# Second group's loads as contiguous halves behind a wait on the third gather of A, and 34 warm-up matmuls for 46

## The chip, the cores and the metric

The kernel runs on the 8 cores of one Trainium2 chip. The metric is the device time in microseconds of the slowest core, as a median over executions. Each core works alone on its share; nothing is exchanged between cores.

## The reference

`x` has 32 sequences of 128 rows and 2048 columns, in fp32. Each sequence has its own adapter, and the result adds a plain linear layer, its bias and a low-rank product of rank 16 to `x`:

```python
result = jnp.einsum('bsd,od->bso', x, base_weight) + base_bias
A = lora_A_w[adapter_ids]
Bw = lora_B_w[adapter_ids]
h = jnp.einsum('bsd,brd->bsr', x, A)
lora_out = jnp.einsum('bsr,bor->bso', h, Bw)
x = x + (result + lora_out)
```

## The kernel before

Four cores share the rows and two the columns: each core computes 1024 rows by 1024 columns over 2048 of depth. It multiplies as 2 x 2 blocks of 512 in Strassen's manner (Winograd's form), with seven products P1, P2, P5, P4, P6, P7, P3, each 512 x 512 over a depth of 1024. A product has two groups (`q` = 0, 1) of four 128-deep steps (`k`), and a group has four row tiles (units). There are 14 groups and 56 units. The fp32 operands are split in two fp32r parts each: ScalarE (ACT) copies `raw_X` to `x_hi` and `raw_Y` to `w_hi` (lines 388 and 392), VectorE (DVE) subtracts to get `x_lo` and `w_lo` (lines 483 and 488), and TensorE (PE) adds three products for each step, hi*hi, hi*lo and lo*hi. The rows of A are gathered by GpSimd (POOL, line 333) into `a_raw`, four gathers of 128 KB ahead of P1 (sequences 0 to 3) and four later. Their two parts stand as extra columns beside `w_hi` (lines 405 on ACT and 497 on DVE), so `h` comes out of the same matmuls. B is gathered at line 344.

**What sets the order at the start.** All plain loads are issued by SyncE (SP) on one queue, in the order of the program: the adapter numbers `ids`, then eight slices of 256 KB (the first group of P1, X and Y for each `k`, `load_first`, line 274), then four halves of 512 KB (the second group of P1, `load_halves`, line 270), a small mask, and then blocks of 1 MB (line 262): X2 q0, Y2 q0, X2 q1, Y2 q1, Y3 q0, X3 q0, X1 q0 (the second load into X1), Y3 q1, X3 q1, X1 q1, and so on. GpSimd issues the four gathers of A as soon as `ids` has landed. It then waits for the last halves of X1 and Y1 to land, and issues two gathers of B and the four other gathers of A.

**PE.** 46 warm-up matmuls on zeros (line 830, count `WARM`) run while the first slices come. `first_group` then takes for each `k` the half of the columns that needs no A (48 matmuls in all), waits for A's columns (`a_lo_done`, 2), and takes the other half (48 matmuls). `second_group` follows (96 matmuls), and then all groups in order, each unit 24 matmuls. P2's first group needs Y2 q0 with a diagonal added by DVE (line 530) ahead of its `w_hi`. From P2 come the first values of `h`; they are turned by a PE matmul (line 709), which waits for `h_cols` from DVE (line 563). DVE's order is a fixed list of what is done at each unit (`SUMS_IN` for the sums of Strassen's form). The sums S1 (line 520), which need X1 q0, stand in that list just ahead of the first `h` values: on DVE, `S1` for both halves, `x_lo` for P5, then lines 547 to 563 for `h`.

Of the kernel before, what the change touches and what calls it, by code (L numbers as in the profile page):

```python
# [31 lines left out]
P = 128  # L32
# [12 lines left out]
HALF = ROWS // 2  # L45
# [9 lines left out]
WIDE = AC + SUB + AC  # L55
BANK = 512
TURN_AT = WIDE
WARM = 46
DMA = 16


# [27 lines left out]
LOADS = {"X1": [("x", 0, 0), ("x", 1, 0), ("x", 0, 1)], "X2": [("x", 0, 1), ("x", 0, 0)], "X3": [("x", 1, 1)],  # L89
         "Y1": [("w", 0, 0), ("w", 1, 1)], "Y2": [("w", 1, 0), ("w", 0, 0)], "Y3": [("w", 0, 1)]}  # L90
# [20 lines left out]
def group_of(product, q):  # L111
    return PRODUCTS.index(product) * GROUPS_OF + q


def split_by(g, h):

    return 2 * h + 2 if g == 0 else GC + 2 * (g - 1) + h + 1


def summed_by(name, q, h=1):  # L120
    return SUMS.index((name, q, h)) + 1
# [25 lines left out]
    return PRODUCTS[n // RT // GROUPS_OF]  # L147


def lora_kernel(nc, xT, wT, first_slices, a_rows, b_rows, ids, row_mask, out):  # L150
    f32, f32r, i32 = mybir.dt.float32, mybir.dt.float32r, mybir.dt.int32
    COPY = mybir.ActivationFunctionType.Copy
    ctx = ExitStack()
    with ctx:
        def sb(name, shape, dt):
            return ctx.enter_context(nc.sbuf_tensor(name, shape, dt))

        def sem(name):
            return ctx.enter_context(nc.semaphore(name))

        raw = {name: sb(f"raw_{name}", [P, GROUPS_OF, GC, HALF], f32) for name in LOADS}
# [28 lines left out]
        half_in = {(name, h): sem(f"half_in_{name}_{h}") for name in ("X1", "Y1") for h in range(2)}  # L190
# [3 lines left out]
        a_in = [sem(f"a_in{seq}") for seq in range(TILES)]  # L194
# [62 lines left out]
        @block.sync  # L257
        def _(sp):
            def load(name, q, nth):
                which, i, j = LOADS[name][nth]  # L260
                what = (xT if which == "x" else wT)[i, j, q]
                sp.dma_start(raw[name][:, q], what).then_inc(raw_in[name, q], DMA)  # L262

            def load_halves(names, q, nth):
                for h in range(2):
                    for name in names:
                        which, i, j = LOADS[name][nth]
                        k = slice(2 * h, 2 * h + 2)
                        what = (xT if which == "x" else wT)[i, j, q, :, k]
                        sp.dma_start(raw[name][:, q, k], what).then_inc(half_in[name, h], DMA)  # L270

            def load_first(k):
                for n, name in enumerate(("X1", "Y1")):
                    sp.dma_start(raw[name][:, 0, k], first_slices[k, n]).then_inc(first_in[name, k], DMA)  # L274

            def store_last(c):
                rows, b = slice(HALF - P, HALF), (RT + len(OUTS)) % STAGES
                cols = slice(HALF + c * SUB, HALF + (c + 1) * SUB)
                sp.dma_start(out[rows, cols], stage[:, b, c * SUB:(c + 1) * SUB]).then_inc(stage_out[b], DMA)

            def store(o, i, j, r):
                rows = slice(i * HALF + r * P, i * HALF + (r + 1) * P)
                sp.dma_start(out[rows, j * HALF:(j + 1) * HALF], stage[:, o % STAGES]).then_inc(stage_out[o % STAGES], DMA)

            sp.dma_start(ids_sb[:], ids).then_inc(ids_in, DMA)
            for k in range(GC):
                load_first(k)

            load_halves(("X1", "Y1"), 1, 0)
            sp.dma_start(mask_sb[:], row_mask).then_inc(mask_in, DMA)  # L290
            for q in range(GROUPS_OF):
                load("X2", q, 0)
                load("Y2", q, 0)
            for q in range(GROUPS_OF):
                load("Y3", q, 0)
                load("X3", q, 0)

                sp.wait_ge(x_lo_done, split_by(group_of("P1", q), 1))
                load("X1", q, 1)
            for q in range(GROUPS_OF):  # L300

                sp.wait_ge(sums_done, summed_by("T1", q))
                load("Y1", q, 1)

                sp.wait_ge(x_lo_done, split_by(group_of("P2", q), 1))
                load("X2", q, 1)
            for r in range(RT):
                sp.wait_ge(c11_staged, r + 1)
                store(r, 0, 0, r)
            for q in range(GROUPS_OF):  # L310

                sp.wait_ge(sums_done, summed_by("S2", q))
                load("X1", q, 2)

                sp.wait_ge(w_lo_done, split_by(group_of("P4", q), 1))
                load("Y2", q, 1)
            for n, (name, r) in enumerate(OUTS):
                sp.wait_ge(staged, n + 1)
                store(RT + n, int(name[1]) - 1, int(name[2]) - 1, r)
            for c in range(2):  # L320
                sp.wait_ge(staged, len(OUTS) + c + 1)
                store_last(c)
            for b in range(STAGES):

                stores = (RT + len(OUTS) + 1) // STAGES + (b == (RT + len(OUTS)) % STAGES)
                sp.wait_ge(stage_out[b], DMA * stores)
# [337 lines left out]
        def _(pe):  # L664
# [163 lines left out]
            pe.wait_ge(warm_cleared, 1)  # L828
            for _ in range(WARM):
                nc.tensor.matmul(acc[:, 7, 0:2 * P], h_stack[:, 0], h_stack[:, 0:2], start=True, stop=True)  # L830
# [12 lines left out]
def build_program(shapes):  # L843
    nc = bass.Bass("TRN2", target_bir_lowering=False, dynamic_dma_scratch_size=4096)
    ins = [nc.dram_tensor(name, shape, mybir.dt.from_np(dt), kind="ExternalInput").ap()
           for name, (shape, dt) in shapes.items() if name not in ("b0", "b1")]
    b_rows = [nc.dram_tensor(name, *[shapes[name][0], mybir.dt.float32], kind="ExternalInput").ap()
              for name in ("b0", "b1")]
    out = nc.dram_tensor("out", (ROWS, COLS), mybir.dt.float32, kind="ExternalOutput").ap()
    xT, wT, first_slices, a_rows, ids, row_mask = ins  # L850
    lora_kernel(nc, xT, wT, first_slices, a_rows, b_rows, ids, row_mask, out)
    return nc


# [59 lines left out]
```

## Time and profile before

| | us |
|---|---|
| Median of 3 runs (lowest to highest) | 187.31 (186.77 to 188.29) |
| The profiled execution's own time | 187.13 |
| Its span on the slowest core (core 0) | 185.6 |
| Spans of the 8 cores | 180.2 to 185.6 |
| PE busy in the span | 174.9 (94%) |
| DVE, ACT busy | 134.3 (72%), 75.9 (41%) |
| HBM read, written | 26.23 MB, 4.19 MB |

The profile is one execution on the slowest core. Times within it count from the span's start. The profiled time is the span and 1.5 us around it. A row of waits says how long an engine stood idle just before an instruction and what released it. A row of DMA issues gives the time from the issue to the landing of all its bytes.

### The profile page before, as it was taken

The numbers are of one execution on the slowest core, as the hardware profiler recorded it, in microseconds if no ns is written. First come the engines' busy times: TensorE is split into PE (matmuls) and PEld (weight loads), VectorE is DVE, ScalarE is ACT, GpSimd is POOL, SyncE is SP. The second block draws the span as 40 slices with busy tenths as digits, with TensorE's granted clock in tenths as the row PEclk, the third lists the DMA queues.
The fourth block names the chain that finished last, engine by engine and source line by source line (L and its number), as shares of the span: only waits on it lengthen the run. The fifth ranks groups of instructions, "written<-read, shape, count | busy, mean of one in ns | idle before, by whom it ended". The sixth has DMA issues, their size and how long they took to land.

```text
span 185.6 us, 3310 instructions; the slowest of 8 cores (180.2 to 185.6 us)
## 1 busy us (share of the span) xinstructions
PE 174.9 (94%) x1159; PEld 162.8 (88%) x1159; DVE 134.3 (72%) x190; ACT 75.9 (41%) x110; POOL 20.9 (11%) x25
## 2 busy tenths in 40 slices
PE   6994699999995999999999999999999999999994
PEld 6993699999995999999999999888888888889883
DVE  1371652553879999999999695799999789994121
ACT  3450824263707357095540704818243170640000
POOL 1820058200013000000700000000050000000000
PEclk9999789999999999999999999999999999999999
DMA  5999889999999729800110994000011002431113
GB/s 68 264 274 200 310 290 326 317 342 345 321 332 343 312 72 316 337 4 2 57 60 0 293 422 194 0 0 0 5 62 51 0 12 101 170 117 57 55 60 113
DMA packets 8095, 30.63 MB, mean 165 GB/s; under 512 B 1296, under 2 KB 1552, under 8 KB 5776
## 3 DMA queue, kind: packets, MB, share of 16 engines
q1 hardware_dynamic: 7056, 27.29, 44.0%
q0 software_dynamic: 1024, 3.15, 5.7%
q8 instruction: 9, 0.15, 0.3%
q14 instruction: 6, 0.05, 0.1%
HBM read 26.23 MB, written 4.19 MB: 164 GB/s over the span
## 4 chain that ended last, share of the span: by engine, by line
PE 66%; DMA 21%; SPq 8%; issue 1%; DVE 1%; ACT 1%; DVEq 0%; ACTq 0%
DMA raw_X<-xT 21%; PE acc L702 11%; PE acc L704 11%; PE acc L703 11%; PE acc L670 10%; PE acc L682 9%; PE acc L674 9%; SPq L262 4%; SPq L274 2%; SPq L270 2%; PE acc L720 1%; PE acc L697 1%; PE acc L694 1%; PE acc L695 1%; PE acc L723 1%
## 5 line engine op out<-in xcount | busy, mean ns | idle before, releaser
L670 PE MATMUL acc<-w_hi,x_hi 128*128 128x256 f32 (+1 forms) x256 | 72.9, 292 | 4.4 <-DVE w_hi L497 4.2
L682 PE MATMUL acc<-w_hi,x_lo 128*128 128x256 f32 (+1 forms) x256 | 71.5, 287 | 0.0
L674 PE MATMUL acc<-w_lo,x_hi 128*128 128x256 f32 x256 | 70.5, 283 | 0.0
L670 PEld LDWEIGHTS acc<-w_hi,x_hi 128*128 128x128 f32 x256 | 48.2, 192 | 4.7 <-issue 4.7
L388 ACT ACTIVATE x_hi<-raw_X 128x1024 fp32r<-128x1024 f32 (+1 forms) x30 | 29.8, 999 | 51.6 <-PE acc L704 25.0
L682 PEld LDWEIGHTS acc<-w_hi,x_lo 128*128 128x128 f32 x256 | 48.0, 191 | 0.0
L674 PEld LDWEIGHTS acc<-w_lo,x_hi 128*128 128x128 f32 x256 | 48.0, 191 | 0.0
L483 DVE TENSOR_TENSOR x_lo<-raw_X,x_hi 128x1024 fp32r<-128x1024 f32 (+1 forms) x30 | 34.5, 1155 | 17.4 <-ACT x_hi L388 17.3
L488 DVE TENSOR_TENSOR w_lo<-raw_Y,w_hi 128x1024 fp32r<-128x1024 f32 (+1 forms) x30 | 34.6, 1156 | 8.6 <-ACT w_hi L392 6.1
L702 PE MATMUL acc<-w_hi,x_hi 128*128 128x512 f32 x88 | 34.7, 394 | 0.0
L704 PE MATMUL acc<-w_hi,x_lo 128*128 128x512 f32 x88 | 34.5, 392 | 0.0
L392 ACT ACTIVATE w_hi<-raw_Y 128x1024 fp32r<-128x1024 f32 (+1 forms) x30 | 29.7, 995 | 11.2 <-DMA raw_Y<-wT 3.9
L703 PE MATMUL acc<-w_lo,x_hi 128*128 128x512 f32 x88 | 34.2, 389 | 0.0
L344 POOL DMA_INDIRECT b_raw<-b,rows_sb x8 | 10.4, 1305 | 111.2 <-DVE b_stack L569 95.7
L520 DVE TENSOR_TENSOR raw_X<-raw_X 128x1024 f32<-128x1024 f32 x16 | 19.0, 1222 | 1.2 <-DMA raw_X<-xT 1.2
L704 PEld LDWEIGHTS acc<-w_hi,x_lo 128*128 128x128 f32 x88 | 16.5, 187 | 3.9
L703 PEld LDWEIGHTS acc<-w_lo,x_hi 128*128 128x128 f32 x88 | 16.5, 188 | 3.5
L702 PEld LDWEIGHTS acc<-w_hi,x_hi 128*128 128x128 f32 x88 | 16.5, 188 | 3.4
L520 DVE TENSOR_TENSOR raw_Y<-raw_Y 128x1024 f32<-128x1024 f32 x16 | 18.9, 1222 | 0.1
L587 DVE TENSOR_TENSOR stage<-acc,v 128x512 f32<-128x512 f32 x11 | 7.5, 690 | 9.6 <-PE acc L704 9.6
L830 PE MATMUL acc<-h_stack 128*128 128x256 f32 x46 | 8.4, 365 | 1.6 <-DVE h_stack L599 1.6
L830 PEld LDWEIGHTS acc<-h_stack 128*128 128x128 f32 x46 | 8.2, 276 | 1.6 <-issue 1.6
(48 smaller groups left out, 97.2 us busy)
## 6 DMA issues: line engine op xcount, KB each, us to landing
raw_X<-xT SPq DMA_DIRECT2D x10, 1024.0 KB, 33.7
raw_Y<-wT SPq DMA_DIRECT2D x8, 1024.0 KB, 25.0
out<-stage SPq DMA_DIRECT2D x15, 256.0 KB, 2.4
raw_X<-first_slices SPq DMA_DIRECT2D x4, 256.0 KB, 5.4
raw_Y<-first_slices SPq DMA_DIRECT2D x4, 256.0 KB, 7.2
raw_X<-xT SPq DMA_DIRECT2D x2, 512.0 KB, 13.3
raw_Y<-wT SPq DMA_DIRECT2D x2, 512.0 KB, 14.6
out<-stage SPq DMA_DIRECT2D x2, 128.0 KB, 1.8
```

Source lines behind the costliest of these rows:

```text
L388: nc.scalar.activation(x_hi[:, g % 2, k:k + n], what, COPY).then_inc(x_hi_done, 1)
L392: nc.scalar.activation(w_hi[:, g % 2, k:k + n, :, AC:AC + SUB], halves(what), COPY).then_inc(w_hi_done, 1)
L483: nc.vector.tensor_tensor(x_lo[:, at[0], at[1]], what, x_hi[:, at[0], at[1]], ALU.subtract).then_inc(x_lo_done, 1)
L488: nc.vector.tensor_tensor(halves(w_lo[:, g % 2, k:k + n]), halves(what), w_hi[:, g % 2, k:k + n, :, AC:AC + SUB], ALU.subtract).then_inc(w ...
L520: nc.vector.tensor_tensor(raw[to][:, q, k], raw[one][:, q, k], raw[two][:, q, k], op).then_inc(sums_done, 1)
L670: nc.tensor.matmul(acc[:, 2 * r + c, n], x_hi[:, g % 2, k, r * P:(r + 1) * P], w_hi[:, g % 2, k, c, n], start=first, stop=False, skip_grou ...
L674: nc.tensor.matmul(acc[:, 2 * r + c, AC:AC + SUB], x_hi[:, g % 2, k, r * P:(r + 1) * P], w_lo[:, g % 2, k, c * SUB:(c + 1) * SUB], start=F ...
L682: return nc.tensor.matmul(acc[:, 2 * r + c, n], x_lo[:, g % 2, k, r * P:(r + 1) * P], w_hi[:, g % 2, k, c, n], start=False, stop=last, ski ...
L702: nc.tensor.matmul(acc[:, bank], hi, w, start=first, stop=False, skip_group_check=True)
L703: nc.tensor.matmul(acc[:, bank], hi, w_lo[:, g % 2, k], start=False, stop=False, skip_group_check=True)
L704: return nc.tensor.matmul(acc[:, bank], lo, w, start=False, stop=last, skip_group_check=True)
L830: nc.tensor.matmul(acc[:, 7, 0:2 * P], h_stack[:, 0], h_stack[:, 0:2], start=True, stop=True)
```

## The change

The four half loads of P1's second group are read from a new input, `second_halves`, in which each half of X and of Y is one contiguous block of 512 KB; before, each was every other 4 KB of a 1 MB block of `xT` or `wT`. The bytes that one partition gets, 4 KB, and their place in SBUF are the same. Ahead of the first of the four, SP now waits until the third gather of A (`a_in[2]`) has landed. `WARM` goes from 46 to 34. The host lays out the new array.

```diff
-WARM = 46
+WARM = 34
...
-            def load_halves(names, q, nth):
-                for h in range(2):
-                    for name in names:
-                        which, i, j = LOADS[name][nth]
-                        k = slice(2 * h, 2 * h + 2)
-                        what = (xT if which == "x" else wT)[i, j, q, :, k]
-                        sp.dma_start(raw[name][:, q, k], what).then_inc(half_in[name, h], DMA)
+            def load_second(h):
+                for n, name in enumerate(("X1", "Y1")):
+                    sp.dma_start(raw[name][:, 1, 2 * h:2 * h + 2], second_halves[h, n]).then_inc(half_in[name, h], DMA)
...
-            load_halves(("X1", "Y1"), 1, 0)
+            sp.wait_ge(a_in[2], DMA)
+            for h in range(2):
+                load_second(h)
             sp.dma_start(mask_sb[:], row_mask).then_inc(mask_in, DMA)
...
+            "second_halves": laid(np.stack([xT[0, 0, 1], wT[0, 0, 1]]).reshape(2, P, 2, 2, HALF).transpose(2, 0, 1, 3, 4)),
```

On SP, from the last slices of the first group to the first blocks of 1 MB, the order before is this:

```order
L274 DMA raw_X<-first_slices 128x512
L274 DMA raw_Y<-first_slices 128x512
L270 DMA raw_X<-xT 128x1024
L270 DMA raw_Y<-wT 128x1024
L270 DMA raw_X<-xT 128x1024
L270 DMA raw_Y<-wT 128x1024
L290 DMA mask_sb<-row_mask 128x1
L262 DMA raw_X<-xT 128x2048
L262 DMA raw_Y<-wT 128x2048
```

The same place on SP after the change, with the semaphore that an instruction waits for in brackets:

```order
L270 DMA raw_X<-first_slices 128x512
L270 DMA raw_Y<-first_slices 128x512
L266 DMA raw_X<-second_halves 128x1024 [waits a_in2]
L266 DMA raw_Y<-second_halves 128x1024
L266 DMA raw_X<-second_halves 128x1024
L266 DMA raw_Y<-second_halves 128x1024
L288 DMA mask_sb<-row_mask 128x1
L262 DMA raw_X<-xT 128x2048
L262 DMA raw_Y<-wT 128x2048
```

No load changes its place; the four halves have another source, and everything from the first of them on stands behind the wait.

On PE the program begins before the change with these rows (the warm-up, then the first slice's matmuls):

```order
L663 UNCONDITIONAL_BRANCH
L830 MATMUL acc<-h_stack 128x256 x46
L670 MATMUL acc<-w_hi,x_hi 128x256 x4
L682 MATMUL acc<-w_hi,x_lo 128x256 x4
L674 MATMUL acc<-w_lo,x_hi 128x256 x4
```

After it, the same place reads:

```order
L661 UNCONDITIONAL_BRANCH
L828 MATMUL acc<-h_stack 128x256 x34
L668 MATMUL acc<-w_hi,x_hi 128x256 x4
L680 MATMUL acc<-w_hi,x_lo 128x256 x4
L672 MATMUL acc<-w_lo,x_hi 128x256 x4
```

Only the count of the first group of matmuls differs; line numbers move by two. The orders of the other engines are unchanged.

## Rows read from the trace of the kernel before

**Rows 1.** Waits of PE, core 0: us in total, times, longest.
```profile
PE acc L670 <- DVE w_hi L497: 4.2, 1, 4.2
PE acc L709 <- DVE h_cols L563: 2.0, 1, 2.0
```

**Rows 2.** Timeline of ACT, core 0: start, us, instruction [idle before, releaser].
```profile
13.71 0.63 ACT L392 ACTIVATE w_hi<-raw_Y 128x512 fp32r<-128x512 f32 x1 [0.61 <-DMA raw_Y<-first_slices]
...
19.29 0.51 ACT L405 ACTIVATE w_hi<-a_raw 128x128 fp32r<-128x128 f32 x2 [4.95 <-DMA a_raw<-a_rows,rows_sb]
```

**Rows 3.** A stretch of core 0 after PE's idle time: PE busy, granted clock, DMA.
```profile
21.30:24.70 3.40, 3.40 (x18) 0.50 0.76 241
```

**Rows 4.** The chain that ended last, core 0: start, us, what.
```profile
16.48 38.68 DMA raw_X<-xT
55.33 1.24 DVE raw_X L520
...
60.02 0.30 PE acc L709
```

**Rows 5.** Waits of PE, core 6.
```profile
PE acc L709 <- DVE h_cols L563: 0.8, 1, 0.8
```

**Rows 6.** Timeline of DVE, core 0, ahead of P2's first group.
```profile
34.82 0.90 DVE L530 TENSOR_TENSOR raw_Y<-raw_Y,eye_raw 128x128 f32<-128x128 f32 x4 [1.05 <-DMA raw_Y<-wT]
...
37.69 1.23 DVE L488 TENSOR_TENSOR w_lo<-raw_Y,w_hi 128x1024 fp32r<-128x1024 f32 x1 [1.56 <-ACT w_hi L392]
```

**Rows 7.** Timeline of PE, core 2, where P2's first group begins.
```profile
39.83 0.37 PE L670 MATMUL acc<-w_hi,x_hi 128*128 128x288 f32 x1 [0.47 <-DVE w_lo L488]
```

**Rows 8.** Stretches of core 0: engines busy, PEclk, DMA share, GB/s last.
```profile
9.00:12.00 3.00, 3.00 (x28) 3.00 (x27) 2.73 (x5) 1.84 (x3) 1.32 (x4) 1.00 1.06 327
12.00:15.00 3.00, 2.80 (x24) 2.63 (x23) 1.39 (x3) 1.27 (x2) 0.00 (x0) 1.00 1.03 182
15.00:18.00 3.00, 1.14 (x10) 0.94 (x8) 0.14 (x1) 0.00 (x0) 0.00 (x0) 1.00 0.97 202
18.00:21.00 3.00, 0.66 (x5) 0.69 (x6) 0.64 (x3) 1.71 (x5) 0.00 (x0) 1.00 0.91 350
...
30.00:36.00 6.00, 6.00 (x52) 6.00 (x51) 3.54 (x8) 2.41 (x4) 2.93 (x2) 1.00 0.99 326
```

**Rows 9.** DMA queue of the gathers, core 0, 9 to 12 us: packets, MB, share.
```profile
q0 software_dynamic: 89, 0.27, 33.8%
```

**Rows 10.** DMA issues, core 0, four single ones: size, us from issue to landing.
```profile
raw_X<-first_slices SPq DMA_DIRECT2D x1, 256.0 KB, 2.8
...
a_raw<-a_rows,rows_sb POOLq DMA_INDIRECT x1, 7.2
...
a_raw<-a_rows,rows_sb POOLq DMA_INDIRECT x1, 9.5
...
raw_Y<-wT SPq DMA_DIRECT2D x1, 512.0 KB, 15.9
```

**Rows 11.** Timeline of core 0: when those four were issued.
```profile
1.50 0.42 SPq L274 DMA_DIRECT2D raw_X<-first_slices  x1
...
4.38 1.10 POOL L333 DMA_INDIRECT a_raw<-a_rows,rows_sb  x1 [0.87 <-POOL rows_sb L352]
...
7.04 0.95 POOL L333 DMA_INDIRECT a_raw<-a_rows,rows_sb  x1 [0.30 <-issue]
...
8.27 0.49 SPq L270 DMA_DIRECT2D raw_Y<-wT  x1
```

**Rows 12.** Stretches of core 0 as the first load starts, columns as in rows 8.
```profile
1.60:3.00 1.40, 1.40 (x6) 1.40 (x7) 0.22 (x3) 1.39 (x2) 0.05 (x1) 1.00 0.26 45
3.00:4.00 1.00, 1.00 (x7) 1.00 (x6) 0.00 (x0) 0.03 (x1) 0.37 (x2) 1.00 2.06 250
```

**Rows 13.** Timeline of PE, core 0: last part of the warm-up and the first slice.
```profile
7.82 2.19 PE L830 MATMUL acc<-h_stack 128*128 128x256 f32 x17
9.85 0.64 PE L670 MATMUL acc<-w_hi,x_hi 128*128 128x256 f32 x4
```

More of the change, by code:

```diff
@@ L147, in product_of, with lora_kernel @@
     return PRODUCTS[n // RT // GROUPS_OF]
-def lora_kernel(nc, xT, wT, first_slices, a_rows, b_rows, ids, row_mask, out):
+def lora_kernel(nc, xT, wT, first_slices, second_halves, a_rows, b_rows, ids, row_mask, out):
     f32, f32r, i32 = mybir.dt.float32, mybir.dt.float32r, mybir.dt.int32
@@ L849, in build_program @@
     out = nc.dram_tensor("out", (ROWS, COLS), mybir.dt.float32, kind="ExternalOutput").ap()
-    xT, wT, first_slices, a_rows, ids, row_mask = ins
-    lora_kernel(nc, xT, wT, first_slices, a_rows, b_rows, ids, row_mask, out)
+    xT, wT, first_slices, second_halves, a_rows, ids, row_mask = ins
+    lora_kernel(nc, xT, wT, first_slices, second_halves, a_rows, b_rows, ids, row_mask, out)
     return nc
```

## The prediction

> **What bounds the kernel now.** I read the waits of PE first, then the timeline and the chain of waits, then the DMA by stretches.
>
> PE is busy 94% of the span, so what can be gained lies in its idle times. On the slowest core, core 0, there are two that matter [rows 1]: 4.2 us at 16 us, and 2.0 us at 58 us. The first is the wait for A's columns. The last slice of X and Y is converted at 13.71 to 14.34, but ACT can convert A only at 19.29, when the gathers have landed [rows 2]. Then the clock falls: from 21.3 to 24.7 us it is 0.50, the lower of TensorE's two levels (1.2 GHz) [rows 3]. 3.4 us at half speed are 1.7 us lost. So the late gathers cost PE 4.2 + 1.7 = 5.9 us on this core.
>
> That is not what the kernel would gain without them, since the second idle time says who is the bound behind. The chain of waits runs through a load of X (X1 q0) that lands at 16.48 + 38.68 = 55.2 us; DVE makes the sum S1 from it at 55.33, and PE starts the turn of `h` at 60.02 [rows 4]. That turn comes 60.02 - 55.33 = 4.7 us after the landing whatever PE did before. PE was there at 58.0, waited 2.0 us, and had it been there 5.9 us sooner it would have waited 7.9 us. Core 6, the second slowest, also waits there, 0.8 us [rows 5]. P2's first group is nearly as tight: Y2 q0 lands at about 34.8 and DVE ends the `w_lo` that this group needs at 37.69 + 1.23 = 38.9 us [rows 6], 4.1 us after the landing; PE comes to it at about 58.0 - 18.0 = 40.0 us: six units of 24 matmuls and six more, 150, lie between there and the turn, at 0.12 us each (51 in 6.0 us [rows 8]). So core 0 has about 1 us of slack there, and core 2 already waits 0.47 us for that `w_lo` [rows 7]. **From 30 to 60 us the kernel goes by the stream of loads on SP's queue,** whose pace in 30 to 36 us is 326 GB/s with the DMA engines busy 0.99 of the time [rows 8]. The time of the changed kernel is that of before, plus or minus what the stream is shifted.
>
> **The change, part by part.**
>
> *34 warm-up matmuls for 46.* The last 17 take 2.19 us, 0.13 us each [rows 13], so 12 fewer end the warm-up 1.5 us sooner, at 8.4 instead of 9.9 us. Nothing follows: PE has the operands of the last slice only after 14.3 us [rows 2], and waits for A behind that. Worth 0. If the clock were still at its lower level for the first group, its 48 matmuls would take twice 0.12 us, 5.8 us more, and PE would reach A's half at 16 + 4 = 20 us or less (the first three slices have slack between them) against 16 us. That is 4 us of a PE that is some 5 us ahead by then, so it is covered by the stream too.
>
> *A lands sooner.* In front of A stand, at 12 us, half loads that now aren't there. In 9 to 12 us DMA moved 327 GB/s [rows 8], and 0.27 MB of the gathers' 4 x 128 KB = 0.52 MB [rows 9]; 0.25 MB are left. The slices end at about that time, as the last is in use at 13.71 [rows 2]. Alone, at 327 GB/s, 0.25 MB take 0.8 us. I take the third gather as landed at 12.9 us and the fourth at 13.4. Bounds: the first landed at 4.38 + 7.2 = 11.6 and the third before the change at 7.04 + 9.5 = 16.5 [rows 10, 11], so the gate opens between 12.0 and 16.5; the low end is nearer, since what slowed the third is mostly the halves. A's columns are then ready at about 15.5, before PE ends the 48 matmuls without A at 16.1. The 4.2 us are gone and the clock has no reason to fall at 21. PE comes to P2 at 40.0 - 5.9 = 34.1 us.
>
> *The loads behind the gate.* SP's queue holds nothing but its eight slices until 12.9 us, and all later loads (the halves, the mask, every 1 MB block) stand behind the wait; so do the gathers of B and the four others of A, which GpSimd issues when the last half has landed. How long until data flow again? The first slice was issued at 1.50; until 3.0 us the rate was 45 GB/s and from 3.0 to 4.0 250 GB/s [rows 11, 12]: 1.4 us. So data flow from 14.3 us, after 1.7 us of nearly empty DMA engines.
>
> *What the stream gets back.* From 12 to 18 us, when halves and gathers ran together, the DMA moved only 182 and 202 GB/s, though the engines were busy; from 18 to 21, with the halves alone, 350 [rows 8]. If the slow pace comes of the two together, it is gone. Bytes from 12 to 21 us, before: 3 x (182 + 202 + 350) = 2.20 MB. After: 0.25 MB of A, and (21 - 14.3) x 340 = 2.28 MB, sum 2.53 MB. The stream is 0.33 MB ahead, at 326 GB/s **1.0 us**. The last half would land at about 21.5 us (before: 8.27 + 15.9 = 24.2 [rows 10, 11]).
>
> The Trainium skill ("DMA: Bandwidth & Descriptors", section "Latency and other measured facts") gives about 0.6 us to the first byte of a load issued by SP; by that figure the hole is 0.8 us shorter than my 1.4 us makes it, and the sum would be a stream 1.8 us ahead, 185.3 us, an estimate by that page. The row of this trace is the one for the same thing, so 1.4 us stays.
>
> *Contiguous halves.* A partition's piece is 4 KB before and after; only its distance to the next in HBM changes, 8 to 4 KB. The 350 GB/s from 18 to 21 us were read with the old distance [rows 8], so I give it nothing; at most it is the whole cure of the slow pace, which the sum has already.
>
> **The sum.** Removed: 5.9 us of PE before 25 us. Taken back: a new wait for Y2 q0's `w_lo` at 38.9 - 1.0 = 37.9, that is 3.8 us, perhaps with a clock that falls again (1.7 us), and the turn at 60.02 - 1.0 = 59.0, which PE reaches at 37.9 + 18.0 = 55.9, or 57.6 with the clock; either is early enough. What stays is the stream's 1.0 us: 187.13 (profiled, span 185.6) - 1.0 = 186.1. The median shown is 0.2 us above the profiled time; I say **186.2 us**.
>
> **The rivals.**
>
> *The stream comes forward by more* (chance 0.28). The gate opens at 12.0 and data flow at 13.4: 7.6 x 350 + 250 KB = 2.9 MB, 0.7 MB ahead, 2.2 us: 184.9 us. At 380 GB/s it is 184.2. For it: between 9 and 12 the slices and gathers together made 327 GB/s, so gathers as such don't slow the DMA. Against: all three numbers must be at their good end.
>
> *The gap costs more than the slow pace did* (0.14). The halves may be slow by themselves after a pause, at about 190 GB/s for six us whatever runs beside them. Then 12 to 21 us carries 0.25 + 6 x 0.19 + 0.7 x 0.35 = 1.64 MB, 0.56 MB behind, 1.7 us: 188.8. A gate that opens at 16.5 gives, at good pace, 0.25 + 3.1 x 0.35 = 1.34 MB, 0.86 MB behind, 2.6 us: 189.8. It decides from a gate at about 13.9 us on: there the empty time and what is won are even. The cores that now have slack end slower too then, since the stream carries all.
>
> *Nothing is to be seen* (0.12). Hole and recovered pace cancel, within 0.3 us: 187.1.
>
> *The stream isn't the bound* (0.04). If the stall of 5.9 us were simply gone: 187.1 - 5.9 = 181.2. The chain speaks against it on cores 0 and 6.
>
> **How the numbers follow.** The likeliest case, a stream ahead by 0.3 to 1.6 us, has 0.42 and gives 185.5 to 186.8. A measurement of this kernel tells about 1% from no change, 185.4 and 189.2 around 187.3. Faster by over 1%: 0.28 + 0.04 = 0.32. Slower by over 1%: 0.11 of the 0.14 of the gap. Within: 0.42 + 0.12 + 0.03 = 0.57. The range for 8 in 10 leaves out the unbounded PE case and the worst gate: 184.3 to 188.8.
>
> **What would show each step.** The wait of PE for `w_hi` of line 497 is gone or under 0.5 us; ACT converts A at 14.5 to 15; the clock stays at 1.00 from 20 to 25 us. A new wait of PE for `w_lo` at 34 to 38 us, about 4 us, and a wait for `h_cols` of 1 to 3 us at 56 to 59 us on core 0. SP issues the first half at 12.9 us; DMA pace over 300 GB/s from 15 to 21; the last half lands at 21.5, X1 q0 at 54.2. If X1 q0 lands at 52 the first rival holds; if at 57 the second. If the wait at P2 is missing though PE comes at 34 us, my reading of the stream as the bound is wrong.

## The result, and the profile after

The changed kernel takes 190.34 us (median of 4 executions, 190.12 to 190.44), the kernel before 187.2 us (186.77 to 188.29) beside it on the same chip. The ratio is 1.0157, with a 95% interval of [1.0113, 1.0202]: it is slower, and lies above the range of the prediction. Some executions of any kernel are over 1.5% longer than its fastest, often on one die alone; these are left out everywhere, which leaves only two or three for some of the experiments.

The profiled execution took 190.34 us itself; its slowest core is core 2 with 188.8 us (before: core 0, 185.6). From the page of core 2, the busy times and the granted clock in 40 slices of 4.7 us:

```profile
PE 174.6 (92%) x1147; PEld 161.6 (86%) x1147; DVE 134.5 (71%) x190; ACT 75.8 (40%) x110; POOL 21.5 (11%) x25
...
PEclk9999999999998599999999999999999999999999
```

PE has the same work as before (174.9 us then), in 3.2 us more. On this core the clock doesn't fall at 21 us any more, as it did in [rows 3]; it falls in the 13th and 14th slice, 56.6 to 66.1 us. (On cores 3 and 6 it also falls earlier, for 3.4 us from 23.9 and from 25.0 us.)

The spans of cores of the changed kernel, with the mean granted clock:

```profile
core 0: 182.8 us, clock 0.991
...
core 2: 188.8 us, clock 0.982
core 3: 187.9 us, clock 0.973
...
core 6: 186.1 us, clock 0.989
...
```

Core 6 has the shortest span of the other seven; before, all eight had 180.2 to 185.6. Core 0 alone is shorter than it was.

The start, on the timeline of ACT, core 2 (start, us, instruction, and in brackets the idle time before it):

```profile
13.29 0.63 ACT L390 ACTIVATE w_hi<-raw_Y 128x512 fp32r<-128x512 f32 x1 [0.73 <-DMA raw_Y<-first_slices]
13.84 0.51 ACT L403 ACTIVATE w_hi<-a_raw 128x128 fp32r<-128x128 f32 x2
16.83 1.06 ACT L386 ACTIVATE x_hi<-raw_X 128x1024 fp32r<-128x1024 f32 x1 [2.48 <-DMA raw_X<-second_halves]
...
24.98 1.06 ACT L390 ACTIVATE w_hi<-raw_Y 128x1024 fp32r<-128x1024 f32 x1 [1.77 <-DMA raw_Y<-second_halves]
```

A is converted at 13.84 us instead of 19.29 [rows 2]. That part does what it should. The last half of Y is there at 24.98 us.

The waits of PE on core 2 (us in total, times, longest), the counterpart of [rows 1]:

```profile
PE acc L707 <- DVE h_cols L561: 4.6, 1, 4.6
PE acc L668 <- ACT w_hi L390: 1.9, 3, 0.8
PE acc L668 <- DVE w_lo L486: 1.9, 2, 1.4
...
PE acc L668 <- ACT v L422: 1.6, 1, 1.6
```

The 4.2 us for A's `w_hi` are gone. The wait for `h_cols`, at the turn, is 4.6 us instead of 2.0. Six shorter waits stand in front of it, 5.4 us in all. Those for `w_hi` are at the first slices, up to 14 us. The others are in P2, as the timelines of PE and DVE show:

```profile
35.29 0.37 PE L668 MATMUL acc<-w_hi,x_hi 128*128 128x288 f32 x1 [1.60 <-ACT v L422]
48.56 0.37 PE L668 MATMUL acc<-w_hi,x_hi 128*128 128x288 f32 x1 [1.37 <-DVE w_lo L486]
...
33.81 2.36 DVE L486 TENSOR_TENSOR w_lo<-raw_Y,w_hi 128x1024 fp32r<-128x1024 f32 x2 [1.55 <-ACT w_hi L390]
```

P2's first group begins at 35.29; 48.56 us is in its second group.

The pace of the loads, by stretches of core 2 (us; PE, PEld, DVE, ACT and POOL busy with their counts; granted clock; DMA share; GB/s), beside [rows 8]:

```profile
9.00:12.00 3.00, 2.19 (x19) 2.02 (x18) 1.85 (x3) 1.85 (x4) 2.35 (x4) 1.00 1.07 320
12.00:15.00 3.00, 2.21 (x19) 2.03 (x18) 1.89 (x5) 1.62 (x4) 0.00 (x0) 1.00 0.42 101
15.00:18.00 3.00, 3.00 (x27) 3.00 (x26) 0.13 (x2) 1.17 (x3) 0.00 (x0) 1.00 1.08 329
18.00:21.00 3.00, 3.00 (x26) 3.00 (x26) 2.25 (x4) 1.35 (x3) 0.00 (x0) 1.00 0.87 168
...
60.00:66.00 6.00, 5.37 (x24) 5.40 (x25) 5.41 (x18) 1.72 (x3) 0.00 (x0) 0.50 0.88 318
```

Between 12 and 21 us there are 3 x (101 + 329 + 168) = 1.79 MB, where before there were 2.20 MB. From 60 to 66 us the granted clock is 0.50.

The same view in half microseconds shows the hole itself:

```profile
12.00:13.00 1.00, 1.00 (x11) 1.00 (x9) 0.56 (x2) 0.56 (x1) 0.00 (x0) 1.00 0.57 172
13.00:13.50 0.50, 0.27 (x3) 0.07 (x1) 0.35 (x1) 0.21 (x1) 0.00 (x0) 1.00 0.25 98
13.50:14.00 0.50, 0.00 (x0) 0.00 (x0) 0.00 (x0) 0.50 (x2) 0.00 (x0) 1.00 0.00 0
14.00:14.50 0.50, 0.43 (x3) 0.46 (x4) 0.47 (x1) 0.35 (x2) 0.00 (x0) 1.00 0.27 25
14.50:15.00 0.50, 0.50 (x7) 0.50 (x6) 0.50 (x3) 0.00 (x0) 0.00 (x0) 1.00 0.83 139
15.00:15.50 0.50, 0.50 (x7) 0.50 (x6) 0.12 (x1) 0.00 (x0) 0.00 (x0) 1.00 0.86 352
```

The DMA engines run dry not only behind the gate but from 12 us on, while the last slice (landed at 13.2 us) and the last gathers come in at 172 and 98 GB/s.

And the chain that ended last, core 2 (start, us, what), to be read beside [rows 4]:

```profile
7.13 6.30 DMA a_raw<-a_rows,rows_sb
13.52 0.33 SPq L266
...
19.82 35.97 DMA raw_X<-xT
55.95 1.23 DVE raw_X L518
57.27 1.07 ACT x_hi L386
...
60.31 0.19 DVE h_cols L561
60.63 0.44 PE acc L707
```

It now runs through the third gather of A, which lands at 7.13 + 6.30 = 13.4 us, then SP's first half at 13.52, and X1 q0, which lands at 19.82 + 35.97 = 55.8 us. The turn stands at 60.63.

**Where the 3.2 us are.** Before, the slowest core turned `h` at 60.02 us and had 185.6 - 60.02 = 125.6 us behind it. After, the turn is at 60.63 and 188.8 - 60.63 = 128.2 us lie behind. So, from slowest core to slowest core, 0.6 us came ahead of the turn, and **2.6 us behind it, where nothing was changed**. On the cores:

| core | turn before | behind it | turn after | wait there | behind it |
|---|---|---|---|---|---|
| 0 | 60.02 | 125.6 | 55.73 | 2.0 | 127.1 |
| 1 | 54.67 | 125.5 | 60.84 | 4.5 | 127.8 |
| 2 | 58.11 | 125.5 | 60.63 | 4.6 | 128.2 |
| 3 | 58.54 | 125.5 | 60.23 | 5.0 | 127.7 |
| 6 | 58.96 | 126.0 | 60.53 | 3.0 | 125.6 |

(Cores 4, 5 and 7 are like 1 to 3: waits of 3.8 to 5.2, 127.1 to 128.2 us behind.) On all cores but 6, what is behind takes 1.2 to 2.7 us more, and there the clock is 0.50 for 3.4 or 6.8 us around the turn.

The slowest cores hide a part of the first half. In the kernel before, core 0 had the latest X1 q0 of all, landed at 55.2 us, against 48.0 to 54.1 on the others. Over the eight cores, X1 q0 lands at 52.1 us before and 54.9 after, and the turn comes at 58.2 and 59.8: in the mean **1.6 us were lost ahead of the turn and 1.7 behind it**. And before, only cores 0 and 6 waited for `h_cols`; on the other six it was ready 0.8 to 2.5 us before PE came. After, all eight wait, 2.0 to 5.2 us.

### The profile page after: what moved, and what is told of

It is laid out like the page before. It is cut to its first block, busy times and chain, and to the rows that moved or that the text cites. A ratio compares the mean times of both kernels' runs of the same rounds, so it can differ in the third digit from the quotient of the medians.

```text
span 188.8 us, 3287 instructions; the slowest of 8 cores (182.8 to 188.8 us)
## 1 busy us (share of the span) xinstructions
PE 174.6 (92%) x1147; PEld 161.6 (86%) x1147; DVE 134.5 (71%) x190; ACT 75.8 (40%) x110; POOL 21.5 (11%) x25
## 4 chain that ended last, share of the span: by engine, by line
PE 66%; DMA 23%; SPq 3%; issue 2%; POOL 1%; DVE 1%; ACT 1%; DVEq 0%; POOLq 0%; ACTq 0%
DMA raw_X<-xT 19%; PE acc L700 11%; PE acc L702 11%; PE acc L701 11%; PE acc L668 10%; PE acc L680 10%; PE acc L672 9%; DMA a_raw<-a_rows,rows_sb 3%; SPq L262 2%; PE acc L718 1%; POOL a_raw L331 1%; PE acc L695 1%; PE acc L692 1%; PE acc L693 1%; DMA ids_sb<-ids 1%
## 5 line engine op out<-in xcount | busy, mean ns | idle before, releaser
L668 PE MATMUL acc<-w_hi,x_hi 128*128 128x256 f32 (+1 forms) x256 | 73.7, 296 | 5.4 <-ACT w_hi L390 1.9
L668 PEld LDWEIGHTS acc<-w_hi,x_hi 128*128 128x128 f32 x256 | 48.6, 193 | 6.6 <-issue 6.6
L342 POOL DMA_INDIRECT b_raw<-b,rows_sb x8 | 11.0, 1378 | 113.7 <-DVE b_stack L567 98.5
L331 POOL DMA_INDIRECT a_raw<-a_rows,rows_sb x8 | 8.3, 1040 | 3.0 <-issue 2.1
L828 PE MATMUL acc<-h_stack 128*128 128x256 f32 x34 | 5.8, 346 | 1.6 <-DVE h_stack L597 1.6
```

Source lines behind the costliest of these rows:

```text
L342: gp.indirect_dma_start(out=b_raw[:, pair], out_offset=None, in_=b_rows[half], in_offset=bass.IndirectOffsetOnAxis(ap=rows_sb[:, at:at + 1 ...
L668: nc.tensor.matmul(acc[:, 2 * r + c, n], x_hi[:, g % 2, k, r * P:(r + 1) * P], w_hi[:, g % 2, k, c, n], start=first, stop=False, skip_grou ...
```

## The experiments

Three theories stood at the start. **The wait** costs the time: it empties the DMA engines and pushes every later load back. **The contiguous halves** are slow to read, all cores at one region (what my second rival had). **The shorter warm-up** moves PE's clock. Each part alone, and the change with the old warm-up, tells these apart. The first four kernels shared one chip and a kernel before at 187.26 us (7 executions, 186.45 to 188.09).

### Contiguous halves alone

```diff
-            load_halves(("X1", "Y1"), 1, 0)
+            for h in range(2):
+                load_second(h)
```

(with `second_halves` as in the change; 46 warm-up matmuls, no wait)

> The kernel before with one part of the change: the four halves are read from contiguous blocks of 512 KB; no wait on A, 46 warm-up matmuls. Theory 1 (the wait ahead of the halves empties the DMA engines, the stream of loads comes later, and PE, idle for longer at the turn of h, runs at the lower clock behind it): without the wait there is nothing to lose, 186.5 to 188, PE waits about 4 us for A at 16 us, 12 to 18 us at about 190 GB/s as before, no second idle time over 3 us. Theory 2 (contiguous blocks of 512 KB are themselves read more slowly, since the changed kernel shows 168 to 234 GB/s from 18 to 21 us on all cores): 188.5 or more, X1 q0 lands 1.5 us later than in the kernel before on most cores.

185.12 us (3 executions, 184.91 to 185.29), ratio 0.9889 [0.9796, 0.9982]: this part alone is faster, which neither theory had expected. Stretches of core 1 of this kernel:

```profile
12.00:15.00 3.00, 2.48 (x21) 2.31 (x21) 1.81 (x3) 1.26 (x2) 0.00 (x0) 1.00 1.01 309
15.00:18.00 3.00, 0.84 (x8) 0.63 (x6) 0.18 (x1) 0.59 (x3) 0.00 (x0) 1.00 1.00 321
18.00:21.00 3.00, 2.54 (x16) 2.57 (x17) 2.35 (x6) 2.97 (x5) 0.00 (x0) 0.81 1.05 335
21.00:24.00 3.00, 3.00 (x18) 3.00 (x17) 3.00 (x3) 1.37 (x2) 1.49 (x2) 0.62 1.02 344
```

Halves and gathers run together as before, and the pace is 293 to 348 GB/s from 12 to 15 us where it was 182 to 222 on the eight cores. **The slow pace belonged to the old layout, not to the gathers.** PE still waits 1.7 to 2.6 us for A (before 3.0 to 4.8), and on cores 0, 1 and 3 its clock still falls at 18 to 24 us, and yet the kernel is the fastest of all. X1 q0 lands at 46.4 to 47.8 us, on cores 2 and 3 at 52; the turn is at 53.6 to 57.0. Only cores 2 (the slowest, 2.8 us) and 3 wait at the turn; for these two, what PE lost before is paid by nobody, as the prediction had it. The other six come to the turn with `h_cols` ready and end 2 us and more ahead of core 2.

### The wait alone

```diff
+            sp.wait_ge(a_in[2], DMA)
             load_halves(("X1", "Y1"), 1, 0)
```

> The kernel before with the other main part: SP waits for the third gather of A ahead of the four halves, which are read as before, every other 4 KB of a block of 1 MB; 46 warm-up matmuls. Theory 1: 189.5 to 191, a stretch of 12 to 15 us at 80 to 150 GB/s, A converted at about 14 us, PE idle 3.5 us or more at the turn of h at about 56 us, the clock at 0.50 for 6.8 us behind that. Theory 2: 187 to 188, since the strided halves are read at 350 GB/s from 15 us on and the stream loses nothing.

188.45 and 189.88 us in two executions, too few for an interval; the second lies in the range of theory 1, the first between the two. Stretches of core 1:

```profile
12.00:15.00 3.00, 3.00 (x27) 3.00 (x27) 1.95 (x5) 1.26 (x4) 0.00 (x0) 1.00 0.32 64
15.00:18.00 3.00, 3.00 (x27) 3.00 (x25) 0.00 (x0) 0.00 (x0) 0.00 (x0) 1.00 0.76 138
18.00:21.00 3.00, 3.00 (x27) 3.00 (x25) 0.14 (x1) 1.30 (x3) 0.00 (x0) 1.00 0.84 126
```

No gather of A runs from 15 us on, and the old halves still come at 138 and 126 GB/s (all cores: 138 to 210 in 15 to 18 us, where the changed kernel has 238 to 336). That is the cross-check to the first experiment, and the theory that contiguous halves are the slow ones falls.

One part of theory 1 missed here. The waits of core 3, the slowest:

```profile
PE acc L671 <- DVE w_lo L489: 3.9, 1, 3.9
...
PE acc L710 <- DVE h_cols L564: 0.4, 1, 0.4
```

PE's idle time fell at the second group of P1, not at the turn. On all eight cores the wait for `h_cols` is under 2.0 us, 125.5 us lie behind the turn, and the clock falls ahead of it, on six of the cores between 23 and 40 us. So the wait alone costs by the late stream, and the loss of clock behind the turn is not a part of every version.

### 34 warm-up matmuls alone

```diff
-WARM = 46
+WARM = 34
```

> The kernel before with 34 warm-up matmuls for 46 alone. Theory 1: 187 to 187.5, no difference; PE starts the first slice up to 1.5 us sooner and still waits for A at 16 us. A rival, that fewer warm-up matmuls leave PE at its lower clock for the first group and bring more time at that clock later on: 188.5 or more, with a granted clock under 1.00 before 16 us.

186.66 us (7 executions), ratio 0.9973 [0.9932, 1.0014]. No difference is seen; the pace stays at 187 and 183 GB/s in 12 to 18 us. The third theory falls.

### The change with 46 warm-up matmuls

```diff
-WARM = 34
+WARM = 46
```

> The changed kernel with 46 warm-up matmuls again. Theory 1: 190 to 190.6, as the changed kernel; its idle time at the turn and the lower clock behind it are there. The rival on the warm-up: 187.5 to 188.5.

189.02 us (10 executions, 187.99 to 189.46), ratio 1.0091 [1.005, 1.0132]. This is a little faster than the 190 to 190.6 expected, and slower than what the rival on the warm-up gave. Against the first experiment this differs by the wait alone: 189.02 - 185.12 = **3.9 us is the price of the wait** beside contiguous halves, and the two intervals don't touch. It is not one core's affair: the mean span of all eight cores, over the same executions, is 181.3 us without the wait and 184.9 with it. On the slowest cores, the first experiment turned at 56.51 with 127.1 us behind (core 2, wait 2.8), this one at 59.51 with 128.1 behind (core 0, wait 4.5): 3.0 us of stream and 1.0 of clock. Its cores 1, 2 and 4, where PE waited 0.9 to 1.5 us, turned at 55 us and end at 180.4 to 180.7.

The four kernels with 46 warm-up matmuls side by side (median; in brackets what came in from 12 to 21 us, mean of the eight cores of the profiled execution):

| | no wait | wait on the third gather |
|---|---|---|
| old halves | 187.26 us (2.38 MB) | 188.45, 189.88 us (1.43 MB) |
| contiguous halves | 185.12 us (2.91 MB) | 189.02 us (1.81 MB) |

In bytes the two parts nearly add: the wait takes 0.9 or 1.1 MB, the contiguous halves bring 0.4 MB behind it and 0.5 without. In time they don't: the wait costs about 1.9 us with the old halves and 3.9 with the contiguous ones, and behind the wait the contiguous halves gain next to nothing. With the wait, the long waits at the turn and the low clock behind them are there only beside contiguous halves. That fits, but isn't shown to be the whole reason.

### The change again, and without its wait

The next four shared a chip and a kernel before at 187.59 us (13 executions).

> The changed kernel, unchanged, beside its own parts on one chip. Both theories: 189 to 190.5; on most cores X1 q0 lands at 53.5 to 56 us, PE waits 4 to 5 us for h_cols at the turn, and the clock is 0.50 for 3.4 to 6.8 us behind that.

189.72 us (10 executions), ratio 1.0072 [1.003, 1.0114]. Here the change costs 2.1 us, not 3.1 as in the first comparison; it is slower in both, and above the prediction's range in both. In the profiled execution, 190.43 us and so one of the two slowest of the ten, X1 q0 and the turn (59.3 to 60.8) are late on all cores; 128.2 to 128.3 us behind it on four, 127.0 to 127.8 on three, 125.5 on core 2, which had waited 1.6 us only.

```diff
-            sp.wait_ge(a_in[2], DMA)
```

> The changed kernel without the wait of SP ahead of the halves; contiguous halves and 34 warm-up matmuls stay. Theory 1 (all that the change loses, it loses by the wait): 184.5 to 186, as the contiguous halves alone. Rival (warm-up count matters together with the contiguous halves): 187 or more.

184.6 and 186.12 us, again two executions and no interval; 4.4 us below the change at their middle. Turns at 56.0 to 57.8, the pace 300 to 384 GB/s in 12 to 15 us. The price of the wait repeats, as far as two executions tell.

### What the clock behind the turn costs

PE is kept busy through the wait at the turn, by matmuls on the identity into the turn's own columns.

```diff
+FILL = 48
...
+                    if ended(n - 2, "P2") == 0:
+                        for _ in range(FILL):
+                            nc.tensor.matmul(acc[:, 7, TURN_AT:TURN_AT + P], eye[:], eye[:], start=True, stop=True,
+                                             skip_group_check=True)
```

> The changed kernel with 48 more matmuls of 128 columns, of the identity by itself into columns of PSUM that nobody reads, on PE just ahead of the first turn of h, so that PE works through 3 to 5 us in which it would wait for h_cols. The computation is otherwise the same. Theory 1a (of the loss of 3 us, most is the lower clock behind the long wait): 186.5 to 188, PE's own wait for h_cols under 2 us, the clock 1.00 from 57 to 66 us. Rival 1b (the later stream alone is the loss, the clock falls without price since other waits cover it): 189.5 to 190.5 although the clock stays at 1.00.

The expectation says too much: the start flag of these matmuls also resets sums of P2 that stand in the same PSUM bank (row tile 3, second half of the columns), so this kernel changes that part of the output. Its instructions and their lengths are the intended ones. Core 0 of this kernel, timeline of PE:

```profile
55.14 5.47 PE L746 MATMUL acc<-eye 128*128 128x128 f32 x48
60.45 0.28 PE L708 MATMUL acc<-eye,h_cols 128*128 128x128 f32 x1
60.55 0.33 PE L669 MATMUL acc<-w_hi,x_hi 128*128 128x256 f32 x1
60.73 0.28 PE L673 MATMUL acc<-w_lo,x_hi 128*128 128x256 f32 x1
```

The same place of core 0 in the change again, without the filling:

```profile
60.69 0.45 PE L707 MATMUL acc<-eye,h_cols 128*128 128x128 f32 x1 [5.28 <-DVE h_cols L561]
60.94 0.53 PE L668 MATMUL acc<-w_hi,x_hi 128*128 128x256 f32 x1
61.26 0.41 PE L672 MATMUL acc<-w_lo,x_hi 128*128 128x256 f32 x1
```

The turn stands at the same time, and behind 5.28 us of idleness a matmul takes 0.41 us instead of 0.28. With the filling **all eight cores have 125.4 to 125.7 us behind the turn**, without it 125.5 to 128.3. So the clock after the turn's wait is worth up to 2.8 us on a core. The total doesn't show it: 189.18 us (5 executions), ratio 1.0018 [0.995, 1.0086], outside the 186.5 to 188 expected and 0.5 us below the change again; and the mean span of all cores over the executions is 185.9 us against 186.0. What the filling gives back it seems to take itself. On seven cores it went on after `h_cols` was ready, and the turn came 0.5 to 4.1 us behind that instead of 0.15. The slowest core, 6, had its filling run from 56.94 to 62.2 us though `h_cols` was ready at 60.4, and turned 1.8 us late: without that it would end at 187.8 - 1.8 = 186.0, an estimate. The other seven end at 184.8 to 186.5.

### The later gathers out of the way

Under the late X1 q0 lies a second thing. A load lands in sixteen parts, and not all come together: in the change again, the last of X2 q1's is 1.6 to 5.3 us behind the middle of its sixteen (their median). Either the restart or the gathers of B and of the other A rows, which GpSimd issues beside the 1 MB loads, leave some DMA engines behind. Here these gathers wait for X2 q1.

```diff
+            gp.wait_ge(*raw_landed("X2", 1, 0))
```

> The changed kernel in which GpSimd issues the two gathers of B and the four later gathers of A only when X2 q1 has landed too (about 37 us), not when the last half has landed (about 24 us). The same bytes move. In the changed kernel the last of X1 q0's bytes land about 5 us after the middle of its landings on seven cores. Theory A (a few DMA engines fall behind while gathers and blocks of 1 MB run together): X2 q1 and Y2 q0 land 1 to 2 us sooner and close together, and the lag comes with the gathers after 40 us, or less of it. Theory B (the lag comes from the restart of SP's queue behind the wait): the lag of 4 to 5 us is there in X2 q1 at 35 to 40 us although no gather runs. The time is 188 to 191 either way, lower if X1 q0 lands before 53 us.

189.16 us (8 executions), ratio 1.0064 [0.9995, 1.0133]. The last of X2 q1 lands at 33.1 to 35.7 us, 0.4 to 1.9 us behind the middle, not 1.6 to 5.3. But where the gathers now run, mostly from 42 us, the same lag is 4.4 to 6.2 us at X1 q0, on the seven cores where it can be read, and that is the load which counts. So the lag comes with the gathers and not with the restart, and moving them doesn't help. It is there without the wait too (2.7 to 7.5 us in the kernel before, 4.0 to 6.8 in the change without its wait; with the contiguous halves alone 6.6 and 7.1 on cores 2 and 3, the two that turn last, and 1.7 to 3.0 on the others). What the wait itself moves is the middle: in the mean of the cores the middle landing of X1 q0 is 47.5 us before, 44.8 with the contiguous halves alone, 48.9 with the wait added and 49.8 in the change. The lag adds to the price on most cores: cores 1, 2 and 4 of the change with 46 warm-up matmuls, which end early, have 1.2 to 2.2 us of it, the others 4.4 to 5.8.

### A shorter wait, and one that leaves half the loads ahead

The last four shared another chip, with a kernel before at 188.41 us (3 executions, 186.74 to 189.23). The two kernels of this section have 46 warm-up matmuls.

```diff
-            sp.wait_ge(a_in[2], DMA)
+            sp.wait_ge(a_in[0], DMA)
```

> Contiguous halves, 46 warm-up matmuls, and SP waits for the first gather of A instead of the third: the wait ends at about 11.7 us instead of 13.4. Theory 1 (the empty stretch of the DMA engines is the price of the wait): the stretch from 12 to 15 us carries 200 to 260 GB/s instead of about 110, X1 q0 lands 1.5 us sooner than with the wait on the third gather, and the time lies between the contiguous halves alone (185.1) and both together (189.0): 186 to 188. If the price were the wait as such (the restart), it would be 188.5 or more.

188.95 us (4 executions), ratio 1.0054 [0.9956, 1.0152]. Not the 186 to 188 expected, but what the rival gave, by which the price is the wait as such. Core 2 still has the hole (core 0, with 260 and 250 GB/s, hardly):

```profile
12.00:15.00 3.00, 2.19 (x16) 2.04 (x17) 1.96 (x3) 2.11 (x5) 0.00 (x0) 1.00 0.35 87
15.00:18.00 3.00, 3.00 (x27) 3.00 (x26) 0.52 (x3) 0.03 (x1) 0.00 (x0) 1.00 1.02 238
```

Core 2 waits 4.8 us at the turn, turns at 60.02 and is the slowest, at 187.1 us; cores 0 and 1 end at 183.7 and 179.7. From 12 to 15 us the cores have 87 to 292 GB/s, so a shorter wait helps some of them and not the slowest.

```diff
+            load_second(0)
+            sp.wait_ge(a_in[2], DMA)
+            load_second(1)
```

> Contiguous halves, 46 warm-up matmuls; the first two halves are issued at once, SP waits for the third gather of A behind them, and then issues the other two and the rest. The queue has 1 MB more in front of the wait. Theory 1: SP's queue is not empty before the wait ends, so 12 to 15 us carry over 280 GB/s, A lands at about 15.5 us, PE waits for A 1 us or less, and the time is 184.5 to 185.8, not slower than the contiguous halves alone. Rival (any wait ahead of the stream costs its time again): 187 or more.

188.12 us (3 executions, 186.85 to 188.34), ratio 0.9981 [0.9853, 1.0109]. Again the rival's 187 or more, not the 184.5 to 185.8 expected; the interval is too wide to tell it from the kernel before. Core 0:

```profile
12.00:15.00 3.00, 2.40 (x18) 2.04 (x17) 1.88 (x4) 1.56 (x3) 0.00 (x0) 1.00 1.06 341
15.00:18.00 3.00, 1.52 (x13) 1.35 (x12) 0.72 (x3) 1.34 (x3) 0.00 (x0) 1.00 0.49 183
```

The first 1 MB covers 12 to 15 us, and the hole comes 3 us later: the third gather, which now shares the DMA engines, lands at 15.1 to 16.2 us, and then the first halves are nearly through (17.5 to 18.2 us). On cores 0, 3 and 5 15 to 18 us carry 142 to 183 GB/s, on the others 264 to 311. So the wait let the engines run dry at its new place too, on some cores; how much of the time that is, these runs don't tell.

### Contiguous halves again, and a shorter filling

> The contiguous halves alone once more, beside the two kernels with a wait at another place: 184.8 to 185.8, 1% faster than the kernel before.

185.81 and 187.56 us beside 188.41, ratio 0.9923 [0.973, 1.0117]. One lies above the 184.8 to 185.8 expected. It points the same way, but this chip alone doesn't show a gain.

```diff
+FILL = 28
...
+                    if ended(n - 2, "P2") == 0:
+                        for _ in range(FILL):
+                            nc.tensor.matmul(acc[:, 7, TURN_AT:TURN_AT + P], eye[:], eye[:], start=False, stop=True,
+                                             skip_group_check=True)
```

(in the changed kernel; without the start flag the other sums of the bank stay)

> The changed kernel with 28 matmuls of the identity ahead of the first turn of h, 3.1 us of PE work at 0.11 us each; 48 of them took 5.2 to 5.5 us and went on past the end of the wait on one core. They add to columns of PSUM that nobody reads and leave the result as it is. Theory 1a (the clock): the turn comes as in the changed kernel, 59.3 to 60.8 us, the time behind it is 125.5 us and not 127 to 128.3, and the slowest core ends at 186 to 186.8: 187.3 to 188.3. Rival 1b: 189.5 or more.

190.31 us (4 executions), ratio 1.0107 [1.001, 1.0204]: missed, and in the rival's range. On six cores 125.5 us lie behind the turn; on cores 5 and 7, where 1.8 and 2.2 us of waiting were left behind the filling, 127.1 and 128.1. The slowest, core 0, had no low clock there at all. Its clock fell earlier, at a wait of 3.3 us for `v`:

```profile
36.00:42.00 6.00, 2.88 (x13) 2.91 (x14) 2.45 (x3) 4.01 (x7) 0.00 (x0) 0.69 1.00 297
42.00:48.00 6.00, 6.00 (x40) 6.00 (x40) 2.90 (x5) 3.83 (x6) 0.00 (x0) 0.74 0.98 341
```

So PE came to the turn late, and then did the filling all the same:

```profile
60.12 3.24 PE L746 MATMUL acc<-eye 128*128 128x128 f32 x28
63.19 0.28 PE L708 MATMUL acc<-eye,h_cols 128*128 128x128 f32 x1
```

`h_cols` was ready at 60.6 us, so the filling itself cost this core about 2.5 us. Filling one wait mends one wait, and costs where there is none. With a late stream PE meets several, and any of them can bring the clock down.

## Why the prediction missed

**"From 30 to 60 us the kernel goes by the stream of loads on SP's queue": right for the slowest cores.** A's columns came 19.29 - 13.84 = 5.5 us sooner and the kernel got slower; with the contiguous halves alone PE still waits for A, the stream comes early, and the kernel is faster. The turn came 60.02 - 55.2 = 4.8 us behind the landing of X1 q0 before and 60.63 - 55.8 = 4.8 us behind it after. But before, six of the eight cores came to the turn later than `h_cols`; they went by PE.

**The warm-up, worth 0: right**, 0.9973 [0.9932, 1.0014].

**"Contiguous halves ... I give it nothing; at most it is the whole cure of the slow pace": this step failed first.** The cure was the whole of it, and it needs no wait: 309 and 321 GB/s in 12 to 18 us with the gathers running, where before had 182 and 202. I argued from the 350 GB/s of 18 to 21 us, read at the old distance. That row was true, and so was the row of 9 to 12 us, where slices and gathers made 327 GB/s together; this second one, which I used for another rival, said that gathers as such don't slow the engines. With it the suspect was the halves' own layout in their first microseconds. So beside contiguous halves the wait had nothing left to cure in the stream, and its whole hole was loss.

**The hole was under-sized.** "I take the third gather as landed at 12.9 us": it was 13.4, since 0.25 MB alone don't move at 327 GB/s but at 172 and then 98. "Data flow from 14.3 us": 25 GB/s until 14.5, 139 until 15.0, full from there. By the sentence "it decides from a gate at about 13.9 us on", a gate at 13.4 would still have been a small gain. It wasn't, because the term behind it, "(21 - 14.3) x 340 = 2.28 MB", measured 3 x (329 + 168) = 1.49 MB from 15 to 21 us and some 0.08 MB before. The stream, forecast 0.33 MB ahead, was 2.20 - 1.79 = 0.41 MB behind, 1.3 us at 326 GB/s. Against the right base, the contiguous halves without the wait, it is 3 x (309 + 321 + 335) = 2.90 MB on core 1 there to 1.79 MB on core 2 here, 1.1 MB or 3.4 us. The runs gave 3.9 and 4.4 us as the price of the wait, with the clock's part.

SP issued the first half at 13.52 us, and no data moved until 14.0. The Trainium skill ("DMA: Bandwidth & Descriptors", section "Latency and other measured facts") puts the first byte of such a load at about 0.6 us, and the rows of half a microsecond, in which the first bytes come 0.5 to 1.0 us behind the issue, agree; the pace is full only from 15.0 us, so my 1.4 us from the kernel's start was the better term for the sum.

**The turn at 59.0, "which PE reaches at 37.9 + 18.0 = 55.9, or 57.6 with the clock; either is early enough": this step failed by 2.6 us.** PE came at 60.63 - 4.6 = 56.0 (53.8 to 57.5 on the eight cores), as forecast, and turned 1.6 us later than forecast. What I left out is that PE's idle time there brings the clock down as it did at 21 us, where I had counted it; and that behind the turn there is no slack to cover it. The sum put this at nothing; it is 2.6 us on the slowest core and 1.7 in the mean. The kernel filled with matmuls shows that it is the idle time: 125.4 to 125.7 us behind the turn on all cores, instead of up to 128.3. That a kernel without it would be faster by as much isn't shown, as the filling cost time of its own. A faster PE in front of a fixed landing can start slower behind it, and not only wait longer.

**The new wait for `w_lo` at P2, 3.8 us: missed in size.** PE came to P2 at 33.7 us on core 2, as on core 0 (34.1 forecast), and waited 1.6 us, by the profile for `v`; DVE's first `w_lo` ended just ahead of that, at 33.81 + 1.23 = 35.0. I had Y2 q0 landing at 34.8 - 1.0 = 33.8 us. It landed at 30.8, and from there to the `w_lo` it took 4.2 us, where I had read 4.1. So the chain was right and the landing wrong. The prediction says that without this wait its reading of the stream is wrong; the 1.6 us and the waits at the turn on all cores say that it isn't. The wait for `w_lo` came in P2's second group instead, 1.4 and 0.5 us at 48.6 and 50.7 us: the last part of Y2 q1 landed at 45.8, 7.0 us behind its middle. The prediction moved all landings by one and the same 1.0 us; they moved by about -4 to +3.

**The rivals.** The second one, "the gap costs more than the slow pace did", has the right mechanism and the right sign, at 188.8 to 189.8. Its reason, halves that are slow by themselves at 190 GB/s, fits the old halves behind a wait (138 to 210 GB/s from 15 to 18 us), and only in part the new ones (329, then 168). It lacked the clock, so that its number is near the measured one is in part luck.

**Taken together:** the good part of the change gives 187.26 - 185.12 = 2.1 us on its own, and beside it the wait takes 3.9 to 4.4 us.

**Open.** Why the loads behind the wait drop to 168 GB/s from 18 to 21 us on core 2, though they are contiguous; the other cores have 179 to 234 GB/s there, and the change again 179 to 244. Why the old halves are slow for their first six microseconds and not later (on core 1 of the kernel before for three only, 410 GB/s from 15 us on). Why the wait costs less beside the old halves. Which DMA engines lag beside the gathers, and why on some cores only. A version faster than both is at hand, the contiguous halves without the wait (185.12 us, 0.9889 [0.9796, 0.9982] on one chip; 0.9923 [0.973, 1.0117] on the other).

## What to carry to other kernels

Where one queue carries every load and the kernel goes by its pace, a wait in that queue can cost its hole to the end of the stream, however early it stands, as it did here; look for the cure of a slow stretch in what the stretch itself reads before ordering loads around it. When an early stall is removed and a later landing doesn't move, PE's idle time gathers in front of that landing, and a single long wait can cost clock behind it which several short ones may not: price the time after the new wait as well as the wait. Compare all cores and not only the slowest, since the slowest of two kernels can be slow for different reasons. Test the parts of a change one by one, as here the sum of a good and a bad part looked like one bad idea.

## What the runs showed of the hardware

- **Pieces of 4 KB at a distance of 8 KB** came at 138 to 210 GB/s on the eight cores behind the wait (15 to 18 us, no gather beside them), the same bytes laid end to end at 238 to 336 GB/s in the same place; without the wait, from 12 to 15 us and with gathers beside them, it is 182 to 222 against 293 to 348. The Trainium skill ("DMA: Bandwidth & Descriptors", section "Latency and other measured facts") reports slow copies at row distances of large powers of two, 207 GB/s at 512 KiB down to 103 at 4 MiB. Here the distance is 8 KB, and the old halves' later stretches (350 GB/s in [rows 8]) were at full pace, so this may be another effect.
- **The clock behind PE's wait at the turn** doesn't follow from the wait's length alone. Behind 1.96 us (core 0 before) 125.6 us were left and no low clock, behind 1.98 us (core 0 after) 127.1 us; behind 3.0 us (core 6 after) again none. With the waits of 4.5 to 5.8 us it fell every time in these profiles, and 1.5 to 2.8 us were lost behind them.
- **Gathers beside 1 MB loads**: with the later gathers held back, the last landing of X2 q1 is 0.4 to 1.9 us behind the middle of its sixteen, and that of X1 q0, which they then overlap, 4.4 to 6.2 us.
